# A spectral product summed before the inverse transform, and a complex mode mixing by three products

### What is the reference?

```python
def _L0_conv_ref(x, ln1_scale, ln1_bias, Wq, bq, Wk, bk, Wv, bv, ln2_scale, ln2_bias, Wo, bo):
    xn = _ln(x, ln1_scale, ln1_bias)
    q = _proj_heads(xn, Wq, bq)
    k = _proj_heads(xn, Wk, bk)
    v = _proj_heads(xn, Wv, bv)
    q_fft = jnp.fft.rfft2(_x_to_patch(q))
    k_fft = jnp.fft.rfft2(_x_to_patch(k))
    out = jnp.fft.irfft2(q_fft * k_fft, s=(P, P))
    out = _patch_to_x(out)
    out = _ln(out, ln2_scale, ln2_bias)
    o = v * out
    ...
    return y + x

def _L1_conv_ref(x, kernel, conv_w, conv_b):
    x_ft = jnp.fft.rfftn(x, axes=(1, 2))
    x_low = x_ft[:, :kmax, :kmax, :]
    filt_low = jnp.einsum('bijc,coij->bijo', x_low, kernel)
    ...
    x_conv = jnp.einsum('bhwc,co->bhwo', x, conv_w) + conv_b
    return jax.nn.gelu(x_filt + x_conv)

x = x + _L0_conv_ref(_gn(x), ...)
x = x + _L1_conv_ref(_gn(x), ...)
```

### What does the change do?

The inverse transform's matrices become one: the real and imaginary products are added on VectorE ahead of it. For that ScalarE writes the real half of the q spectrum twice, its imaginary half once with a sign, and copies the two halves of the k spectrum from PSUM, swapped. In the second layer the four real products per complex one become three (k_re x_re, -k_im x_im, and (k_re + k_im)(x_re + x_im)); VectorE adds the halves of the latter two arrays before TensorE sums 64 instead of 128 blocks, and VectorE forms both parts of the filter. The sum k_re + k_im is made by VectorE in the last eight output passes.

```diff
             def q_spectrum(d, part):
+                q = bank[Q_SPEC]
                 if part == 0:
                     act.wait_ge(q_spec_mm, d + 1)
                     need(act, prod_ready, d)
-                    s_.activation(q_spec[:, :], bank[Q_SPEC][:, :], ACT.Copy)
+                    s_.activation(q_spec[0:64, :], q[0:64, :], ACT.Copy)
+                    s_.activation(q_spec[64:128, :], q[0:64, :], ACT.Copy)
                 if part == 1:
-                    s_.activation(q_swap[0:64, :], bank[Q_SPEC][64:128, :], ACT.Copy)
+                    s_.activation(q_swap[0:64, :], q[64:128, :], ACT.Copy, scale=im_sign[64:128, :])
                 if part == 2:
-                    s_.activation(q_swap[64:128, :], bank[Q_SPEC][0:64, :], ACT.Copy).then_inc(q_spec_ready, 1)
+                    s_.activation(q_swap[64:128, :], q[64:128, :], ACT.Copy).then_inc(q_spec_ready, 1)
+
+            def swap_k(e):
+                act.wait_ge(k_spec_mm, e + 1)
+                s_.activation(k_swap[0:64, :], bank[K_SPEC][64:128, :], ACT.Copy)
+                s_.activation(k_swap[64:128, :], bank[K_SPEC][0:64, :], ACT.Copy).then_inc(k_swapped, 1)
...
+                    if g == 1 and before:
+                        swap_k(d - 1)
                     if g == 2:
                         row_q(d)
...
-                s_.activation(k_both[PIX:2 * PIX, part], k_both[0:PIX, part], ACT.Copy).then_inc(k_copied, 1)
+                s_.activation(k_re[PIX:2 * PIX, part], k_re[0:PIX, part], ACT.Copy)
+                s_.activation(k_im[PIX:2 * PIX, part], k_im[0:PIX, part], ACT.Copy).then_inc(k_copied, 1)
...
-            def product_re(e):
-                dve.wait_ge(k_spec_mm, e + 1)
+            def product(e):
                 dve.wait_ge(q_spec_ready, e + 1)
                 need(dve, back_mm, e)
+                dve.wait_ge(k_swapped, e + 1)
                 v.tensor_tensor(prod_re[:, :], bank[K_SPEC][:, :], q_spec[:, :], ALU.mult)
-
-            def product_im(e):
-                v.tensor_tensor(prod_im[:, :], bank[K_SPEC][:, :], q_swap[:, :], ALU.mult).then_inc(prod_ready, 1)
+                v.tensor_tensor(prod_im[:, :], k_swap[:, :], q_swap[:, :], ALU.mult).then_inc(cross_ready, 1)
+                dve.wait_ge(cross_ready, e + 1)
+                v.tensor_tensor(prod_re[:, :], prod_re[:, :], prod_im[:, :], ALU.add).then_inc(prod_ready, 1)
...
+            with dve.Fori(K_AT, DIM) as d:
+                v_part(d)
+
+                dve.wait_ge(k_copied, d - K_AT + 1)
+                part = bass.ts(d - K_AT, K_PART)
+                v.tensor_tensor(k_sum[:, part], k_re[:, part], k_im[:, part], ALU.add).then_inc(k_summed, 1)
                 o_part(d)
...
-            for dst, k, x_at in ((mac1, k_re, xm[:, :, 0:1]), (mac2, k_im, xneg.unsqueeze(2)),
-                                 (mac3, k_re, xm[:, :, 1:2]), (mac4, k_im, xm[:, :, 0:1])):
+
+            def products(dst, k, x_at, ready):
                 for h in range(2):
                     part = slice(h * half, (h + 1) * half)
                     v.tensor_tensor(of_mac(dst)[:, part], of_mac(k)[:, part],
-                                    x_at.to_broadcast([128, C * AB, C])[:, part], ALU.mult).then_inc(tail["mac"], 1)
-            dve.wait_ge(tail["mac_sum"], 1)
-            v.tensor_copy(filt.rearrange("p (o f r) -> p f o r", o=C, f=AB)[:, :, :, 0],
-                          bank[4][:, 0:128].rearrange("p (f o) -> p f o", f=AB)).then_inc(tail["filt"], 1)
+                                    x_at.to_broadcast([128, C * AB, C])[:, part], ALU.mult).then_inc(ready, 1)
+
+            def fold_halves(dst, pieces, products_before):
+                dve.wait_ge(tail["mac_part"], products_before)
+                n = MAC // 2 // pieces
+                for i in range(pieces):
+                    a, b = dst[:, n * i:n * i + n], dst[:, MAC // 2 + n * i:MAC // 2 + n * i + n]
+                    v.tensor_tensor(b, b, a, ALU.add).then_inc(tail["mac"], 1)
+
+            products(mac1, k_re, xm[:, :, 0:1], tail["mac"])
+            products(mac2, k_im, xneg.unsqueeze(2), tail["mac_part"])
+            fold_halves(mac2, 1, 2)
+            products(mac3, k_sum, xsum.unsqueeze(2), tail["mac_part"])
+            fold_halves(mac3, 2, 4)
...
-                t_.matmul(bank[BACK][:, :], inv_re, prod_re[:, :], start=True, stop=False)
-                t_.matmul(bank[BACK][:, :], inv_im, prod_im[:, :], start=False, stop=True).then_inc(back_mm, 1)
+                t_.matmul(bank[BACK][:, :], inv, prod_re[:, :], start=True, stop=True).then_inc(back_mm, 1)
...
+            channel_sum(4, mac1, 0, 2, 1)
+            channel_sum(6, mac2, C // 2, 1, 3)
+            channel_sum(MODES_BANK, mac3, C // 2, 2, 4)
```

More of the change, by code:

```diff
@@ L45 @@
 K_AT = 24
-SMALL = 3 * DIM * CH + 2 + 2 * DIM
+SMALL = 3 * DIM * CH + 2 + 2 * DIM + 1
 def dft_constants():
@@ L60, in dft_constants @@
     ang = lambda uv: 2 * np.pi * ((uv[0] * pi + uv[1] * pj) % P) / P
-    fwd, inv_re, inv_im = (np.zeros((PIX, PIX)) for _ in range(3))
+    fwd, inv = (np.zeros((PIX, PIX)) for _ in range(2))
     half, singles = PIX // 2, len(own) // 2
[L63 to L66, removed]
+    for i, (a, b) in enumerate(zip(own[:singles], own[singles:])):
+        both, diff = np.cos(ang(a)) + np.cos(ang(b)), np.cos(ang(a)) - np.cos(ang(b))
+        fwd[:, i], fwd[:, half + i] = both / 2, diff / 2
+        inv[i], inv[half + i] = both / PIX, diff / PIX
     for i, uv in enumerate(pair):
@@ L69, in dft_constants @@
         fwd[:, r], fwd[:, half + r] = np.cos(ang(uv)), -np.sin(ang(uv))
-        inv_re[r], inv_re[half + r] = 2 * np.cos(ang(uv)) / PIX, -2 * np.cos(ang(uv)) / PIX
-        inv_im[r] = inv_im[half + r] = -2 * np.sin(ang(uv)) / PIX
+        inv[r], inv[half + r] = 2 * np.cos(ang(uv)) / PIX, -2 * np.sin(ang(uv)) / PIX
     def heads(a, pixels):
@@ L81, in heads @@
         return cols(np.ascontiguousarray(b.T).reshape(HP, PIX, 128)).T
-    start = [heads(fwd, 0), heads(inv_re, 1), heads(inv_im, 1), eye, batch_sum]
+    start = [heads(fwd, 0), heads(inv, 1), eye, batch_sum]
     gh, gw = np.divmod(np.arange(PIX), P)
@@ L148, in program @@
         x_lo = sb("x_lo", [128, KC, TOK], f32r)
-        o_hi = sb("o_hi", [128, M], f32r)
+        k_swap_at = -(-nc.sbuf_base // 32) * 32
+        k_swap = sb("k_swap", [128, M])
+        o_hi = nc.alloc_sbuf_tensor_at("o_hi", [128, M], f32r, offset=k_swap_at)
         o_lo = nc.alloc_sbuf_tensor_at("o_lo", [128, M], f32r, offset=q_swap_at)
@@ L158, in program @@
         sum_sq = sb("sum_sq", [128, M])
-        const = sb("const", [128, 5, 128])
+        const = sb("const", [128, 4, 128])
         small = sb("small", [128, SMALL])
@@ L162, in program @@
         ln1_col = small[:, 3 * DIM * CH:3 * DIM * CH + 2]
-        ln2_row = small[:, 3 * DIM * CH + 2:].rearrange("p (n d) -> p n d", n=2)
+        ln2_row = small[:, 3 * DIM * CH + 2:SMALL - 1].rearrange("p (n d) -> p n d", n=2)
+        im_sign = small[:, SMALL - 1:SMALL]
         stat = sb("stat", [128, 256])
         bank = [ctx.enter_context(nc.psum_tensor(f"bank{i}", [128, 512], f32)) for i in range(8)]
-        fwd, inv_re, inv_im, ident, batch_mean = (const[:, i, :] for i in range(5))
+        fwd, inv, ident, batch_mean = (const[:, i, :] for i in range(4))
         Q_ACC, K_ACC, COL, Q_SPEC, K_SPEC, BACK, SQ = (0, 1, 2, 3, 4, 6, 7)
@@ L196, in program @@
         k_re, k_im = store[:, 0:MAC], store[:, MAC:2 * MAC]
-        mac4 = store[:, 2 * MAC:3 * MAC]
+        k_sum = store[:, 2 * MAC:3 * MAC]
         end_at = 3 * MAC
@@ L225, in program @@
         filt_t = scratch(C * AB * 2).rearrange("p (h n) -> p h n", h=2)
-        xneg = scratch(C * AB)
+        xneg, xsum, filt_im = (scratch(C * AB) for _ in range(3))
         out_sb = mac3[:, 0:FEAT].rearrange("p (g m) -> p g m", g=SG)
@@ L250, in program @@
         q_spec_mm, q_spec_ready, k_spec_mm = sem("q_spec_mm"), sem("q_spec_ready"), sem("k_spec_mm")
-        prod_ready, back_mm, y_ready = sem("prod_ready"), sem("back_mm"), sem("y_ready")
+        k_swapped, cross_ready, prod_ready = sem("k_swapped"), sem("cross_ready"), sem("prod_ready")
+        back_mm, y_ready = sem("back_mm"), sem("y_ready")
         sq_ready, sums_ready = sem("sq_ready"), sem("sums_ready")
@@ L255, in program @@
         o_hi_ready, o_lo_ready = sem("o_hi_ready"), sem("o_lo_ready")
-        end_in, k_in, k_copied = sem("end_in"), sem("k_in"), sem("k_copied")
+        end_in, k_in, k_copied, k_summed = sem("end_in"), sem("k_in"), sem("k_copied"), sem("k_summed")
         stored = sem("stored")
@@ L259, in program @@
             "x1", "xg_dve", "xg_act", "xp", "grid", "tw", "tw_sum", "modes", "xw", "cT", "cTs", "mac",
-            "mac_sum", "filt", "fT", "fTs", "e", "eprod", "zsum", "sum", "gelu", "out")}
+            "mac_part", "mac_sum", "filt_part", "filt", "fT", "fTs", "e", "eprod", "zsum", "sum", "gelu", "out")}
         GN_STEPS, GN_SUM, GN_VAR = 11, 4, 5
@@ L268, in program @@
         END_LOADS = 3
```

(61 more changed lines are left out.)

### Where does the old version spend its time?

The page is one execution under the profiler, slowest core; times in us unless marked ns, Lnnn a source line. Parts: engine busy times, 40 slices in busy tenths (PEclk is TensorE's granted clock), DMA queues, the critical chain, the costliest instruction groups (busy, mean ns, idle before and its releaser), DMA issues.

```text
span 1706.7 us, 21566 instructions
## 1 busy us (share of the span) xinstructions
PE 1646.9 (96%) x7286; PEld 1315.1 (77%) x7286; DVE 1466.7 (86%) x1068; ACT 1171.2 (69%) x872; POOL 18.8 (1%) x26
## 2 busy tenths in 40 slices
PE   2999999999999999999998999999999999999888
PEld 2777777777777777777776888888888888888686
DVE  6888888888888888888888999999999999999573
ACT  4877676776776767767765777777777777777421
POOL 0000000000000000000000000000000000000021
PEclk9999999999999999999999999999999999999879
DMA  6888888888889888888886999999999999999300
GB/s 264 329 331 309 330 313 318 324 313 315 331 309 331 313 316 323 317 312 333 309 314 257 378 374 378 379 373 378 376 376 382 377 342 414 422 377 360 136 1 26
DMA packets 75267, 544.50 MB, mean 319 GB/s; under 512 B 8370, under 2 KB 8499, under 8 KB 9396
## 3 DMA queue, kind: packets, MB, share of 16 engines
q1 hardware_dynamic: 74964, 543.02, 83.6%
q10 hardware_dynamic: 288, 1.28, 0.2%
HBM read 543.22 MB, written 1.05 MB: 319 GB/s over the span
## 4 chain that ended last, share of the span: by engine, by line
PE 94%; DVE 3%; issue 1%; ACT 1%; DMA 1%; POOL 0%; SPq 0%; DVEq 0%; ACTq 0%; POOLq 0%
PE bank L881 27%; PE bank L883 27%; PE bank L882 27%; PE bank L900 2%; PE bank L906 2%; PE bank L911 2%; PE bank L916 2%; PE bank L917 2%; PE bank L1048 1%; PE bank L948 1%; PE bank L1005 1%; PE bank L1074 1%; DVE w_lo L634 1%; DMA store<-in_x 1%; PE bank L1012 0%
## 5 line engine op out<-in xcount | busy, mean ns | idle before, releaser
L634 DVE TENSOR_TENSOR w_lo<-arena,w_hi 128x2048 fp32r<-128x2048 f32 x512 | 1157.4, 2285 | 120.5 <-ACT w_hi L358 118.1
L358 ACT ACTIVATE w_hi<-arena 128x2048 fp32r<-128x2048 f32 x512 | 968.3, 1910 | 205.3 <-PE bank L883 196.9
L881 PE MATMUL bank<-w_hi,x_hi 128*128 128x512 f32 x1536 | 643.8, 419 | 1.9 <-DVE x_lo L621 1.9
L883 PE MATMUL bank<-w_hi,x_lo 128*128 128x512 f32 x1536 | 600.4, 391 | 0.0
L882 PE MATMUL bank<-w_lo,x_hi 128*128 128x512 f32 x1536 | 599.3, 390 | 0.0
L881 PEld LDWEIGHTS bank<-w_hi,x_hi 128*128 128x128 f32 x1536 | 288.6, 188 | 82.3 <-issue 23.1
L882 PEld LDWEIGHTS bank<-w_lo,x_hi 128*128 128x128 f32 x1536 | 288.7, 188 | 79.1 <-issue 23.0
L883 PEld LDWEIGHTS bank<-w_hi,x_lo 128*128 128x128 f32 x1536 | 288.2, 188 | 61.9
L881 PE MATMUL bank<-w_hi,o_hi 128*128 128x512 f32 x512 | 204.9, 400 | 12.4 <-DVE w_lo L634 12.4
L883 PE MATMUL bank<-w_hi,o_lo 128*128 128x512 f32 x512 | 201.9, 394 | 0.0
L882 PE MATMUL bank<-w_lo,o_hi 128*128 128x512 f32 x512 | 201.4, 393 | 0.0
(11 more groups left out here) (136 smaller groups left out, 797.7 us busy)
## 6 DMA issues: line engine op xcount, KB each, us to landing
arena<-in_L_conv_Wq SPq DMA_DIRECT2D x128, 1024.0 KB, 4.8
arena<-in_L_conv_Wk SPq DMA_DIRECT2D x128, 1024.0 KB, 4.8
arena<-in_L_conv_Wv SPq DMA_DIRECT2D x128, 1024.0 KB, 4.8
arena<-in_L_conv_Wo SPq DMA_DIRECT2D x128, 1024.0 KB, 4.8
store<-in_L_conv_kernel SPq DMA_DIRECT2D x1, 2048.0 KB, 14.7
store<-in_end_const SPq DMA_DIRECT2D x1, 1556.0 KB
store<-in_x SPq DMA_DIRECT2D x2, 512.0 KB, 7.2
store<-in_L_conv_bo ACTq DMA_DIRECT2D x1, 1024.0 KB, 9.4
```

The source lines that it names most:

```text
L358: s_.activation(w_hi[:, g, :], ring[:, slot, :], ACT.Copy).then_inc(hi_done, 1)
L634: v.tensor_tensor(w_lo[:, slot, :], ring[:, slot, :], w_hi[:, g, :].bitcast(f32), ALU.subtract).then_inc(lo_done, 1)
L881: t_.matmul(acc, a_hi, hi, start=start, stop=False)
L883: last = t_.matmul(acc, a_lo, hi, start=False, stop=stop)
```

### What were the times without the change?

| | |
|---|---|
| median of 3 runs | 1706.38 us (1704.76 to 1709.4) |
| profiled execution, its time | 1708.48 us |
| its span in the profile | 1706.7 us |
| TensorE busy (matmuls) | 1646.9 us, 96% |
| VectorE busy | 1466.7 us, 86% |
| ScalarE busy | 1171.2 us, 69% |
| DMA queue of the weights, share of 16 engines | 83.6% |
| chain that ended last, by engine | TensorE 94%, VectorE 3% |

### What happened to the run time?

Change in run time: -2.3%.

The changed kernel takes 1668.7 us (median of 4 runs, 1666.92 to 1672.25) against 1707.89 us of the kernel before in the same comparison: a ratio of 0.9771, 95% interval 0.9746 to 0.9796. The profiled execution has a span of 1668.5 us, 38.2 us less than before.

What follows compares the result with a forecast made beforehand. The prediction took TensorE to set the pace of the q/k passes and add up the mode products without a gap. Its sum was 1706 - 27 - 14.5 + 2, about 1667 us, 8 times in 10 between 1659 and 1682.

Steps and rivals of the forecast that it cites:

- One inverse product per pass holds TensorE for 0.85 us, not for the 590 ns of its record: q/k passes: of two inverse products one goes, freeing 1.09 - 0.24 = 0.85 us of TensorE, judged by neighbours' starts.
- 32 passes give 27 us: q/k passes: the 0.85 us saved on TensorE in each of 32 passes makes 27 us less.
- VectorE and ScalarE have room for the added work: q/k passes: VectorE at 23.8 us against a TensorE pass of 25.2 us, so TensorE should still set the pace.
- The sum comes under 2 us before TensorE asks for it: q/k passes: VectorE's sum waits for the k spectrum copies, yet is ready with under 2 us to spare.
- Half the mode products gone is 14.5 us: End of kernel: 128 mode products take about 29 us on TensorE; 64 remain after VectorE's folds, 14.5 us less.
- VectorE was to be no later than before with its products: Mode mixing at the end: the folds replace two of eight 2.2 us products, so VectorE is no later.
- Against it stands the sum of the two kernel parts on a full VectorE, likely 2 us: Last eight output passes: 0.68 us each on a nearly full VectorE costs at most 5.5 us, likely 2.
- The strongest way to slower: q/k passes: k copies delay weight splits, VectorE's chain sets each pass; 1.5 us lost per pass, about 1715 us; slower 0.03.

Runs made afterwards that it cites:

- the mode mixing alone: Only the second layer's three-product mixing with VectorE folds was added to the kernel before, keeping its two inverse products; 1695.76 us, ratio 0.9932.
- the spectral product alone: Only the single inverse product per q/k pass was added to the kernel before, keeping its four-product mode mixing; 1683.38 us, ratio 0.9866.

### Why was the prediction right?

The forecast was 1667 us, and 1668.7 us were measured. The main cause is TensorE's time: it sets the pace of the q/k passes (the 32 passes that make q and k of one feature each) and of the mode sums at the end, and the change takes products from both. Of the 38.2 us by which the profiled execution got shorter, 26.1 came out of the q/k passes and 14.2 out of the mode mixing; 0.8 came just ahead of the output passes, and 2.8 were lost where these begin.

- *One inverse product per pass holds TensorE for 0.85 us, not for the 590 ns of its record.* Right. Passes are 26.29 us apart before and 25.45 after, 0.84 less. With the one product issued twice the passes went back to 26.29 us and the kernel to 1695.23 us.
- *32 passes give 27 us.* Slightly too many. The 31 steps from the first to the last q spectrum gave 26.1 us. The last pass gave nothing, because what follows it waits for VectorE.
- *VectorE and ScalarE have room for the added work.* Right for the passes. The forecast set 23.8 us of VectorE's work against a TensorE pass of 25.2 us; measured were 22.8 us busy (638.97 us in 713 us of passes) against 25.45. With a further 0.68 us operation of VectorE in each, passes stayed 25.4 us apart (788.7 / 31) and the kernel took 1667.28 us.
- *The sum comes under 2 us before TensorE asks for it.* Right: 1.94 to 1.95 us from the third pass to the last but one. In the last pass only 0.59 us were left.
- *Half the mode products gone is 14.5 us.* Right to 0.3 us: the stretch from the mode weights to the filter went from 38.6 to 24.4 us, and with the mode mixing alone changed it was shorter by 14.1 us, too. VectorE was to be no later than before with its products; it was 0.5 us later (18.95 against 18.43 us after the mode weights), which cost nothing, because TensorE was busy for 4.4 us more.
- *Against it stands the sum of the two kernel parts on a full VectorE, likely 2 us.* This step failed, and its size came out by chance. From the first output product to the last v turn (TensorE's transposition of a v block, once in each output pass) it is 674.1 us in the changed kernel, which makes that sum, and 674.1 us with the spectral product alone changed, which does not make it (673.9 us before): no cost of the sum shows. Between the first and the last v turn, which takes in the start of the output passes, the spectral product alone lost 2.8 us (692.6 against 689.8 us), the mode mixing alone 0.5 us. The loss is at the handover from the q/k passes to the output passes. There VectorE's mean and variance, not TensorE's products, set when the first output product can start, and VectorE comes to them 1.83 us later after its last k spectrum than before, 1.33 of them for the k copies. The forecast looked at each stage in its steady course and not at the step between two stages, where the lead of VectorE over TensorE is what counts.

The strongest way to slower, that VectorE's longer chain would set each pass, was the right thing to fear in kind: that chain does set the one step at the handover. In the passes it lacks 1.94 us of doing so, and the weight splits, which the k copies were feared to delay, are ready at least 3.1 us before the products that use them (3.9 before the change).

The Trainium skill's page "FP8 and Floating Point Precision", TensorE Precision Notes, says that a true FP32 product takes four passes through the array. Ordinary products of the weight tiles start about 0.23 us apart; if such a product is one pass, four would be an estimated 0.92 us by that page, and the inverse product measured 0.84 to 0.85 us, so the traces agree within a tenth.

### What carries over to other kernels?

Price an instruction of a pipelined engine by how far it moves its neighbours' starts, not by its own record: here 0.85 us, where each of its two records shows 0.59. Work may be moved from the engine that sets the pace to one that is 90% busy, as long as each result is ready before the first engine asks for it; the spare time is read in the timeline of one pass, and doubling one operation on the receiving engine shows that it is real. Look separately at the steps between stages, because an engine that has room in a loop can set the pace of the one step after it, and then the last pass's gain is lost and the added work is paid.

### What did the runs show of the hardware?

The copy of a q half that takes its factor from a column of SBUF (`scale=im_sign`) is longer than a copy of the same half without it: 687 against 594 ns for 64x512, the medians of 32 records each in the changed kernel.

```profile
L418 ACT ACTIVATE q_swap<-bank,small x32: 685/687/687, 62.9 to 852.5; 64x512 f32<-64x512 f32 x32
```
```profile
L420 ACT ACTIVATE q_swap<-bank x32: 592/594/597, 63.6 to 853.2; 64x512 f32<-64x512 f32 x32
```

The Trainium skill's page "ScalarE: Activation LUTs", under What ACT_TABLE_LOAD costs, gives about 93 ns for each such operand. These rows agree: 93 ns.

At the start of the output passes of the changed kernel TensorE waited 2.67 us for VectorE, up to 875.77. From 876.80 us on it was granted the lower of its two levels, 1.2 instead of 2.4 GHz: products that had started 0.23 us apart then started 0.41 to 0.43 us apart. The mean granted clock of 871.1 to 884 us was 0.87.

```profile
876.57 0.42 PE L924 MATMUL bank<-w_hi,x_hi 128*128 128x512 f32 x1
...
876.80 0.61 PE L925 MATMUL bank<-w_lo,x_hi 128*128 128x512 f32 x1
...
877.21 0.63 PE L926 MATMUL bank<-w_hi,x_lo 128*128 128x512 f32 x1
877.63 0.63 PE L924 MATMUL bank<-w_hi,x_hi 128*128 128x512 f32 x1
```

This stretch cost nothing, since TensorE then waited another 5.83 us for VectorE.
